# Attention in two halves of 512 queries, with one accumulator bank and one bank for turning

**Trace summary.** How to read it: one execution, slowest core, us unless ns; L and a number is a source line. 1 busy time by engine, 2 the same in 40 slices (tenths; PEclk the granted TensorE clock), 3 DMA queues, 4 the chain that set the end, 5 groups by cost and what they waited for, 6 DMA issues and landing times.

```text
span 617.9 us, 12910 instructions
## 1 busy us (share of the span) xinstructions
PE 561.8 (91%) x4532; PEld 297.5 (48%) x4532; DVE 305.4 (49%) x1052; ACT 394.0 (64%) x669; POOL 178.2 (29%) x353
## 2 busy tenths in 40 slices
PE   5999998579969899999999999999966999999997
PEld 3667776345645421313232322222123777777786
DVE  3788766327867610404040404041824766666763
ACT  0003100146746799999999999999954565665554
POOL 5535410136876300000000000010024465455430
PEclk9999999998988899999999999999995999999999
DMA  8829018100000000003000000020000000000000
GB/s 180 213 67 286 6 9 30 6 2 1 1 1 2 1 1 0 3 0 107 1 0 0 0 0 0 0 86 1 0 2 1 11 21 12 21 21 20 21 11 30
DMA packets 10762, 18.09 MB, mean 29 GB/s; under 512 B 2137, under 2 KB 8857, under 8 KB 10426
## 3 DMA queue, kind: packets, MB, share of 16 engines
q1 hardware_dynamic: 10714, 17.46, 12.9%
HBM read 14.44 MB, written 2.36 MB: 27 GB/s over the span
## 4 chain that ended last, share of the span: by engine, by line
PE 67%; ACT 14%; issue 9%; DVE 5%; POOL 3%; ACTq 1%; DMA 0%; DVEq 0%; SPq 0%; POOLq 0%
ACT arena L860 12%; PE ps L1210 10%; PE ps L1337 9%; PE ps L1326 8%; PE ps L1197 7%; PE ps L954 3%; PE ps L1132 3%; PE ps L940 3%; PE ps L1143 2%; PE ps L982 2%; PE ps L956 2%; PE ps L1304 2%; PE ps L1115 2%; PE ps L1218 1%; PE ps L1327 1%
## 5 line engine op out<-in xcount | busy, mean ns | idle before, releaser
L860 ACT ACTIVATE arena<-ps 128x1024 f32<-128x1024 f32 x256 | 238.2, 1064 | 6.6 <-PE ps L1197 4.9
L1210 PE MATMUL ps<-arena,v_op 128*32 128x512 f32 x1024 | 137.0, 608 | 0.5 <-ACT arena L860 0.5
L1197 PE MATMUL ps<-arena 64*128 64x512 f16 x512 | 89.6, 387 | 15.2 <-ACT arena L860 9.7
L1197 PEld LDWEIGHTS ps<-arena 64*128 64x128 f16 x512 | 21.6, 93 | 127.8 <-ACT arena L860 91.2
L1326 PE MATMUL ps<-arena 128*128 128x256 f16 x432 | 58.1, 275 | 3.2 <-DVE arena L1701 3.2
L1575 DVE COPY o_acc<-ps 128x512 f32<-128x512 f32 x16 | 11.1, 692 | 97.2 <-PE ps L1210 97.2
L648 POOL COPY v_op<-v_all 128x576 f32 (+1 forms) x8 | 5.4, 669 | 181.2 <-PE ps L1210 181.2
L1337 PE MATMUL ps<-arena 128*128 128x288 f16 x288 | 56.7, 286 | 0.0
L911 ACT ACTIVATE arena<-ps,b_sb 128x256 f32<-128x256 f32 x72 | 33.5, 465 | 29.5 <-PE ps L1327 28.6
L1705 DVE TENSOR_TENSOR arena<-arena 128x256 f16<-128x256 f32 x72 | 33.7, 468 | 31.5 <-ACT arena L914 30.4
L1326 PEld LDWEIGHTS ps<-arena 128*128 128x128 f16 x432 | 40.6, 98 | 13.7 <-issue 6.6
(11 more groups left out here) (223 smaller groups left out, 991.7 us busy)
## 6 DMA issues: line engine op xcount, KB each, us to landing
arena<-in_W_fold SPq DMA_DIRECT2D x1, 2304.0 KB, 17.6
x_sb<-in_x SPq DMA_DIRECT2D x2, 1152.0 KB, 14.9
out<-arena SPq DMA_DIRECT2D x16, 144.0 KB, 1.8
arena<-in_w_mod SPq DMA_DIRECT2D x1, 1944.0 KB, 11.3
qkn<-in_w SPq DMA_DIRECT2D x1, 1296.0 KB, 6.2
qkn<-in_x_t SPq DMA_DIRECT2D x1, 1152.0 KB, 7.6
v_all<-in_x_t SPq DMA_DIRECT2D x1, 1152.0 KB, 22.2
qkn<-in_w SPq DMA_DIRECT2D x1, 1152.0 KB, 5.9
```

The lines of the kernel that those rows point to most:

```text
L860: act.activation(prob[:, u % 8, :], ps[:, 2 * slot_of(u):2 * slot_of(u) + 2, :].rearrange("p a q -> p (a q)"), ACT.Exp, scale=HD ** -0.5). ...
L1197: mm = pe.matmul(bank(slot, e), qk_op[rows, 1 - par, 1, h, P128 * kt:P128 * kt + P128], qk_op[rows, 1 - par, 0, h, 512 * a:512 * a + 512], ...
L1210: mm = pe.matmul(ps[32 * h:32 * h + 32, 6 + a, :], v_op[:, par, kt, h, :], prob[:, (2 * w + h // 2) % 8, 512 * (h % 2):512 * (h % 2) + 512 ...
```

**Starting point.**

| | before |
|---|---|
| time, median of 3 (lowest to highest) | 617.91 us (617.58 to 619.79) |
| time of the profiled execution | 619.6 us |
| span of the profiled execution | 617.9 us |
| granted TensorE clock, mean | 0.978 |
| TensorE busy | 561.8 us (91%) |
| ScalarE busy | 394.0 us (64%) |
| VectorE busy | 305.4 us (49%) |
| GpSimd busy | 178.2 us (29%) |
| exponentials (256), busy | 238.2 us |
| weighing of V (1024 matmuls), busy | 137.0 us |
| scores (512 matmuls), busy | 89.6 us |

**Reference program.**

```python
q = _ln(q, g_q)
k = _ln(k, g_k)
attn = jax.nn.softmax(jnp.einsum('bhqd,bhkd->bhqk', q, k) * HD ** (-0.5), axis=-1)
o = jnp.einsum('bhqk,bhkd->bhqd', attn, v)
...
h = jax.nn.gelu(xn2 @ w1 + b1, approximate=True)
x = x + g_mlp[:, None, :] * (h @ w2 + b2)
```

**Modification.** The order of a group's units becomes: all keys for queries 0 to 511, then all keys for queries 512 to 1023. One bank (6) accumulates, first for the one half and then for the other; VectorE copies it between them. Bank 7 alone takes the turnings, in single-bank pieces: q and k of a pair of heads apart, the output in two halves of 512 queries. The three slots of two banks hold scores only. The loops over groups are written out. GpSimd splits w1 (scale, cast, subtract) ahead of the end of attention; VectorE splits w_proj in the first group and w2 in the last.

```diff
-C_FIRST_BANKS = ((0, 1, 2), (6, 7, 3))
-T_AFTER = {7: 0, 9: 1}
-O_AFTER = 3
-def ring_units():
...
+C_FIRST_BANKS = ((0, 1, 2), (4, 5, 3))
+SLOTS = 3
+PV, CHAIN = 6, 7
+O_PIECES = {1: 0, 3: 1}
+T_PIECES = {6: (0, 0), 7: (0, 1), 8: (1, 0), 9: (1, 1)}
...
+            def split_up():
+                low, rest = slice(REM, 2 * REM), slice(0, PARTS * REM)
+                pool.wait_ge(w1_loaded, 16 * (1 + PARTS))
+                for c in range(2):
+                    pool.tensor_scalar(w1_sb[:, c, :], w1_sb[:, c, :], W_SCALE, None, ALU.mult).then_inc(w1_scaled, 1)
...
+                for c in range(2):
+                    pool.tensor_copy(w1_h[:, c, :], w1_sb[:, c, :]).then_inc(w1_half, 1)
...
+                for c in range(2):
+                    pool.tensor_tensor(w1_l[:, c, :], w1_sb[:, c, :], w1_h[:, c, :], ALU.subtract).then_inc(w1_split, 1)
...
-            def scores(g, u, par, slot):
-                kt, a, h = u // 4, u // 2 % 2, u % 2
+            def scores(g, u):
+                a, kt, h = u // 16, u // 2 % TILES, u % 2
+                n = 32 * g + u
...
+                wait(pe, exp_done, n - SLOTS + 1)
...
-            def weigh_v(g, w, par):
-                kt, a = w // 2, w % 2
+            def weigh_v(g, w):
+                a, kt = w // TILES, w % TILES
                 pe.wait_ge(exp_done, 32 * g + 2 * w + 2)
-                if w < 2:
-                    pe.wait_ge(vop_ready, g + 1)
-                    wait(pe, oacc_ready, 2 * g + a - 1)
+                if kt == 0:
+                    if a == 0:
+                        pe.wait_ge(vop_ready, g + 1)
+                    wait(pe, oacc_ready, 2 * g + a)
                 for h in range(HG):
-                    mm = pe.matmul(ps[32 * h:32 * h + 32, 6 + a, :], v_op[:, par, kt, h, :],
+                    mm = pe.matmul(ps[32 * h:32 * h + 32, PV, :], v_op[:, g % 2, kt, h, :],
...
+            for g in range(GROUPS):
                 for v in range(16):
...
+                    scores(g, 2 * v)
+                    scores(g, 2 * v + 1)
+                    if v >= PV_LAG:
+                        weigh_v(g, v - PV_LAG)
+                    elif g > 0:
+                        weigh_v(g - 1, 16 - PV_LAG + v)
+                    if g > 0 and v in O_PIECES:
+                        i = O_PIECES[v]
+                        if i == 0:
+                            wait(pe, op_ready, 2 * HP * (g + 1))
+                        else:
+                            pe.wait_ge(o_ready, 2 * g - 1)
+                        turn_o(g - 1, i)
+                    if g + 1 < GROUPS and v in T_PIECES:
+                        h, a = T_PIECES[v]
+                        if h == a == 0:
+                            wait(pe, o_ready, 2 * g)
+                        else:
+                            pe.wait_ge(op_ready, 2 * HP * (g + 1) + 2 * h + a)
+                        turn_qk(g + 1, h, a, CHAIN)
...
+            def read_output(g, a):
+                dve.wait_ge(pv_done, 16 * g + 8 * a + 8)
+                wait(dve, oT_psum, 2 * g + a - 1)
+                dve.tensor_copy(o_acc[:, 512 * a:512 * a + 512], ps[:, PV, :]).then_inc(oacc_ready, 1)
...
+            def group_b(g):
+                if g > 0:
+                    read_output(g - 1, 1)
+                    divide_output(g - 1, 0)
+                if g + 1 < GROUPS:
+                    split_qk(g + 1)
+                if g > 0:
+                    divide_output(g - 1, 1)
+                if g + 1 < GROUPS:
+                    for h, a in ((0, 0), (0, 1), (1, 0)):
+                        read_operands(g + 1, h, a, CHAIN)
+                if g == 0:
+                    split_proj()
+                if g + 1 == GROUPS:
+                    dve.wait_ge(vop_ready, GROUPS)
+                    where(dve, False, split_down)
+                read_output(g, 0)
+                if g + 1 < GROUPS:
+                    read_operands(g + 1, 1, 1, CHAIN)
```

More of the change, by code:

```diff
@@ L333, in build @@
         wscaled, wqkv_split = sem("wscaled"), sem("wqkv_split")
+        w1_scaled, w1_half, w1_split = sem("w1_scaled"), sem("w1_half"), sem("w1_split")
         w_half, w_split, hh_ready, hl_ready, xh_ready, xsplit_ready = (
@@ L699, in c_out_residual, with split_up_after_rows @@
                                    gate_bias[:, 1, b, :], ALU.add).then_inc(xgb2_ready[j], 1)
-            where(pool, False, lambda: pool.wait_ge(o_ready, GROUPS // 2))
-            where_shifted(pool, lambda: pool.wait_ge(row_done, ROW_TILES))
-            pool.wait_ge(t_psum, HP * GROUPS)
+            def split_up():
[3 more added lines that the diff above has]
+                    pool.tensor_scalar(w1_sb[:, c, :], w1_sb[:, c, :], W_SCALE, None, ALU.mult).then_inc(w1_scaled, 1)
+                pool.tensor_scalar(w1_sb[rest, 2, :], w1_sb[rest, 2, :], W_SCALE, None, ALU.mult).then_inc(w1_scaled, 1)
+                pool.wait_ge(w1_scaled, 3)
+                for c in range(2):
+                    pool.tensor_copy(w1_h[:, c, :], w1_sb[:, c, :]).then_inc(w1_half, 1)
+                pool.tensor_copy(w1_h[rest, 2, :], w1_sb[rest, 2, :]).then_inc(w1_half, 1)
+                pool.wait_ge(w1_half, 3)
+                for c in range(2):
+                    pool.tensor_tensor(w1_l[:, c, :], w1_sb[:, c, :], w1_h[:, c, :], ALU.subtract).then_inc(w1_split, 1)
+                pool.wait_ge(w1_split, 2)
+                pool.tensor_tensor(w1_h[low, 2, :], w1_sb[low, 2, :], w1_h[low, 2, :], ALU.subtract).then_inc(w1_split, 1)
+                pool.wait_ge(w1_split, 3)
+            def split_up_after_rows():
+                pool.wait_ge(row_done, ROW_TILES)
+                split_up()
+            where(pool, False, split_up)
+            where_shifted(pool, split_up_after_rows)
+            pool.wait_ge(o_ready, GROUPS)
+            pool.wait_ge(t_psum, 2 * HP * GROUPS)
             for j in range(2):
@@ L709, in _ @@
                 c_low(j, j)
-            pool.wait_ge(o_ready, GROUPS)
+            pool.wait_ge(o_ready, 2 * GROUPS)
             for j in range(2):
@@ L856, in exp_unit @@
             def exp_unit(g, u):
-                act.wait_ge(s_ready, 32 * g + u + 1)
+                n = 32 * g + u
+                slot = 2 * (n % SLOTS)
+                act.wait_ge(s_ready, n + 1)
                 wait(act, pv_done, 16 * g + u // 2 - 3)
-                act.activation(prob[:, u % 8, :], ps[:, 2 * slot_of(u):2 * slot_of(u) + 2, :].rearrange("p a q -> p (a q)"),
+                act.activation(prob[:, u % 8, :], ps[:, slot:slot + 2, :].rearrange("p a q -> p (a q)"),
                                ACT.Exp, scale=HD ** -0.5).then_inc(exp_done, 1)
-            def slot_of(u):
-                return next(p for pair in RING_PAIRS for kind, n, p in pair if (kind, n) == ("S", u)) % 3
-            def group_b(g):
+            for g in range(GROUPS):
                 for u in range(32):
                     exp_unit(g, u)
[L870 to L874, removed]
             def row_tile_act(g, h, t, n):
@@ L1133, in qkv, with turn_qk @@
                 pe.matmul(to, xT_h[0:REM_ROWS, j, 2, :], wqkv_high[0:REM_ROWS, 2, cols], start=False, stop=True).then_inc(qkv_psum, 1)
-            def bank(slot, a):
-                return ps[:, 2 * slot + a, :]
-            def turn_qk(g_next, h, slot):
+            def turn_qk(g_next, h, a, bank):
                 pe.wait_ge(split_ready, 4 * g_next + 4)
[L1140 to L1144, removed]
+                to = ps[:, bank, :].bitcast(F16)
+                for t in range(TILES):
+                    mm = pe.transpose(to[:, P128 * t:P128 * t + P128],
+                                      qk_split[:, t, a, 2 * h:2 * h + 2, :].rearrange("p e r -> p (e r)"), ident16[:, :])
                 mm.then_inc(t_psum, 1)
@@ L1167, in step_a @@
                     pe.wait_ge(vop_set, 3)
-                    turn_qk(0, 0, 0)
+                    for a in range(2):
+                        turn_qk(0, 0, a, a)
                 qkv(n, j, 2)
             tiles_of(pe, step_a)
[L1174 to L1188, removed]
@@ L1190, in scores @@
-            def scores(g, u, par, slot):
-                kt, a, h = u // 4, u // 2 % 2, u % 2
+            def scores(g, u):
+                a, kt, h = u // 16, u // 2 % TILES, u % 2
+                n = 32 * g + u
+                if n == 2:
+                    pe.wait_ge(qkn_ready, 2 * NT)
+                    pe.wait_ge(v_kept, NT)
+                wait(pe, exp_done, n - SLOTS + 1)
                 if u < 2:
-                    pe.wait_ge(op_ready, HP * g + h + 1)
+                    pe.wait_ge(op_ready, 2 * HP * g + 2 * h + 2)
@@ L1195, in scores @@
                 for e in range(2):
                     rows = slice(ROWS * e, ROWS * e + ROWS)
-                    mm = pe.matmul(bank(slot, e), qk_op[rows, 1 - par, 1, h, P128 * kt:P128 * kt + P128],
-                                   qk_op[rows, 1 - par, 0, h, 512 * a:512 * a + 512], start=True, stop=True,
```

(90 more changed lines are left out.)

**Predicted.** ScalarE's exponentials were taken to bound attention at 28.8 us a group, against 30.68 us seen. 617.9 us - 9.4 (eight groups) + 0.6 (ending) = 609 us, range 604.0 to 616.0 us.

**Effect.** Run time went up by 0.8%.

| | before | after |
|---|---|---|
| time, median (lowest to highest) of 5 | 617.91 us (617.35 to 619.79) | 624.04 us (621.43 to 625.58) |
| ratio to before, 95% interval | 1 | 1.008 (1.0052 to 1.0109) |
| span of the profiled execution | 617.9 us | 619.6 us (the fastest of its five) |
| exponentials, busy | 238.2 us | 236.9 us |
| ScalarE's idle time ahead of them | 6.6 us | 10.6 us |

The account below looks back on a forecast made before the run.

Parts of the forecast that it names:

- The step that failed: Before the end of attention: the halves of w1 move to idle GpSimd, off a VectorE not late; no time charged.
- The gain per group: In attention: 1.9 us a group put down to the turnings, 0.7 us allowed back, about 1.2 us gained.
- floor: In attention: ScalarE's two exponentials every 1.80 us, sixteen such pairs, set at least 28.8 us for a group.
- the four steps of TensorE with a turning piece: In each group: 1.54 + 0.5 = 2.04 us each against 1.80 us, some 1.0 us behind in all, mostly absorbed.
- the hand-over of the one accumulator: Twice a group weighing waits for VectorE's copy, 0.69 us; about 1.04 us of other TensorE work lets little show.
- The rival that was named: VectorE's copy late at 16 handovers, about 1 us each: 634 us, or 625 if the gain stays; slower overall 0.08.
- The ending: After the last group: division and turning in two dependent steps cost about 0.6 us.

**Why the prediction was wrong.**

The forecast was 609 us, a gain of 9 us; the kernel took 624.04 us against 617.91 us, ratio 1.008 (1.0052 to 1.0109).

**The main cause.** In the last group but one, GpSimd splits w1 at the moment when VectorE splits q and k for the last group; this is called the meeting below. VectorE's six instructions there took 14.00 us; in the group before they took 2.59 us. Division, turning and scores stand behind them, and ScalarE, which sets the pace of attention, idled for 7.17 + 0.83 us. With the split of w1 back on VectorE and all else as changed, the ratio to before was 0.9899 (0.9877 to 0.9921). With GpSimd's same work begun some 2.6 us later, once VectorE was through, it was also 0.9899 (0.9878 to 0.9921). And the split of w1 on GpSimd alone, put into the kernel before, made that kernel 1.0142 (1.0125 to 1.0159) times as long. From the changed kernel to the one with the later start, the ratios give 1.008 / 0.9899 = 1.018, about 11 us.

**The step that failed** is the one that moved w1 to GpSimd "which idles there" and priced it at nothing. Idle it was, but the forecast looked at whether GpSimd and VectorE had time, not at what they run at the same time. In the changed kernel two casts of VectorE, 0.82 us alone, took 6.69 us beside two scalings of GpSimd of 6.42 us, and a subtraction of two operands in SBUF took 3.43 us instead of 0.75 us; in the kernel with the later start VectorE's reads from PSUM kept their 0.75 and 0.69 us beside GpSimd. It is not a matter of one tensor: the casts and the scalings both work on the buffer `qkn`, but VectorE's copies within the split's own buffer, which GpSimd does not touch, were stretched too, from 0.30 to 1.25 us. The Trainium skill, page "SBUF — State Buffer", section "Who interferes with whom", says that VectorE and GpSimd share a pair of SBUF ports as an exclusive lock held for a whole instruction, and that VectorE's instructions with two SBUF inputs (against a GpSimd instruction that reads SBUF), or copies and casts in a two-port mode, fall under it. The traces agree as far as they go: the subtractions have two SBUF inputs and were held up, the reads from PSUM were not; no row shows in which mode the casts and copies ran.

**The gain per group: right in kind, too large in size.** The forecast gave 1.2 us a group; the same place of a group recurs after 29.81 us where it took 30.68 us, 0.87 us less. Two terms were off. A pair of exponentials takes 1.81 us, so sixteen make a floor of 28.96 us (forecast 28.8 us). And the four steps of TensorE with a turning piece, 2.08 us each (forecast 2.04 us), leave 29.81 - 28.96 = 0.85 us behind, where 0.7 us was allowed for them and for the hand-over of the one accumulator together. Between the turnings the chain of waits now holds exponentials alone, as forecast; which part brought it, the slots kept for scores, the smaller pieces or the bank of their own, no run takes apart.

From the first exponential to the end of the last, attention took 244.87 us before, and 238.85 and 239.30 us with the split of w1 back on VectorE and begun later: 5.6 to 6.0 us less. Eight times 0.87 us would be 7.0 us, but the first group has no output to turn and the last no q and k. By the ratio the whole kernel gained 1.01% of 617.91 us, 6.2 us (4.9 to 7.6 us). Even without the failed step the kernel would so have fallen short of the forecast 9 us.

**The rival that was named**, a late copy of the single accumulator at each of 16 hand-overs (625 or 634 us), did not occur: over all weighings TensorE waited 0.8 us for it. The kernel ended on the slower side by another way.

**The ending** was forecast 0.6 us longer, for dividing and turning in two dependent steps. From the last exponential to the first evacuation behind it ScalarE waits 4.77 us instead of 4.12 us: 0.65 us, right for that step. But from the last exponential to the end of the span 163.1 us became 164.2 us, and 164.9 and 164.6 us in the two kernels without the meeting. No run shows where the other 0.5 to 1.1 us come from.

**What stays open.** Attention took 247.55 us in the changed kernel's trace, 8.25 us more than with the later start, and ScalarE's 8.0 us of idle time make up nearly all of it. The medians differ by 9.9 us (624.04 and 614.18 us), and the ratios by about 11 us, as the kernel before stood at 617.91 us beside the one and at 620.72 us beside the other. The profiled execution of the changed kernel is the fastest of its five, 2.6 us under the median; whether the meeting costs more in the other executions was not seen.

**What to carry to other kernels.**

Before work moves to an engine that "has time", lay it against the other engines' instructions in the same microseconds: in these traces GpSimd's work cost VectorE nothing while VectorE read PSUM, and much while VectorE cast, copied or subtracted within SBUF, where its short instructions ended only behind GpSimd's long ones. If the short one feeds the critical chain, hold the long work back until it is through: here a single wait was worth 1.8%. And when a change of several parts comes out slightly slower, compare the groups with those before, and the same piece of work in a group that is disturbed with one that isn't: here they showed a gain of 0.87 us a group and one loss of 8 us.

**What the runs showed of the hardware.**

- In the meeting VectorE got about one instruction through for each of GpSimd's: its six instructions, 14.00 us, were spread over six of GpSimd's, while GpSimd lost little (a scaling of 96 rows took 3.32 us against 3.12 us with the later start).
- The wait also goes the other way. With w1 on VectorE, a copy of 288 columns by GpSimd took 2.22 us beside VectorE's scaling of w1 in SBUF, which began at 409.21 us; just ahead of it, while VectorE read PSUM, such a copy took 0.43 us. GpSimd's timeline of that kernel, 385 to 430 us:

```profile
408.29 0.43 POOL L654 COPY arena<-o_tok 128x288 f32<-128x288 f32 x1 [15.26 <-PE ps L1114]
...
409.43 2.22 POOL L654 COPY arena<-o_tok 128x288 f32<-128x288 f32 x1
```

- GpSimd's scaling of 1152 columns in place, float32, took 3.12 us with the later start, nearly three times its cast of as many columns to float16 (2.24 us for two).
- After TensorE had run no matmul from 399.51 to 406.37 us, eight weighings took 1.54 us at a granted clock of 0.67 (408 to 410 us), and 1.06 us at 1.00 just behind.
